# Attention keys turned and scored in groups of four column chunks instead of two

### What does this kernel compute?

```python
def xattn(query, key):
    a = jnp.einsum('bqd,bkd->bqk', query, key)
    e = jax.nn.softmax(a, axis=-1)
    return jnp.einsum('bqk,bkd->bqd', e, key)
...
x = x + xattn(layernorm(x), ctx)                 # no projections: the keys are also the values
x = x + attn(layernorm(x), Wq, bq, Wk, bk, Wv, bv)
x = x + ffn(layernorm(x), weight_q3, weight_ranges, bias)
```

### What was edited?

Pairs of chunks become groups of four. A group is one block of keys, half of the ring. The transposes run one group ahead of the scores, so a tile starts with a whole block turned ahead of the weighing of the tile before. The tokens `xn2` are turned ahead of the fourth group, and the projection stands ahead of the third group's scores. The waits on the ring count groups instead of pairs. Copies and matmuls are the same in number and size.

```diff
-PAIRS = DC // 2
-XN2_PAIR, PROJECT_PAIR = 3, 5
+GC = 4
+GROUPS = DC // GC
+XN2_GROUP, PROJECT_GROUP = 2, 2
...
-            def turn_pair(t, j):
-                s = slot_of(t, j // 2)
-                if j % 2 == 0:
-                    pe.wait_ge(keys_loaded[s], 64 * slot_use(t, j // 2))
-                for c in (2 * j, 2 * j + 1):
+            def turn_group(t, j):
+                s = slot_of(t, j)
+                pe.wait_ge(keys_loaded[s], 64 * slot_use(t, j))
+                for c in range(GC * j, GC * j + GC):
...
-            turn_pair(0, 0)
+            turn_group(0, 0)
             for t in range(NT):
-                turn_pair(t, 1)
-                for j in range(PAIRS):
-                    if j == XN2_PAIR and t >= 1:
+                for j in range(GROUPS):
+                    if j == XN2_GROUP and t >= 1:
                         turn_xn2(t - 1)
-                    if j + 2 < PAIRS:
-                        turn_pair(t, j + 2)
-                    if j == PROJECT_PAIR and t >= 1:
+                    if j + 1 < GROUPS:
+                        turn_group(t, j + 1)
+                    if j == PROJECT_GROUP and t >= 1:
                         project(t - 1)
-                    score_pair(t, j)
+                    score_group(t, j)
...
                 if t + 1 < NT:
                     turn_last(t + 1)
-                    turn_pair(t + 1, 0)
+                    turn_group(t + 1, 0)
...
-            def empty_pair(t, j):
-                if j % 2 == 0:
-                    place_last(t, j // 2)
-                if t >= 1 or j >= 4:
-                    act.wait_ge(pair_scored, PAIRS * t + j - 3)
-                for c in (2 * j, 2 * j + 1):
+            def empty_group(t, j):
+                place_last(t, j)
+                if t >= 1 or j >= 2:
+                    act.wait_ge(group_scored, GROUPS * t + j - 1)
+                for c in range(GC * j, GC * j + GC):
...
-                    if j == 4:
+                    if j == 2:
                         for u in own[:1]:
                             exp_slice(u)
```

More of the change, by code:

```diff
@@ L70, in tokens, with group @@
         order.extend((kind, t, u) for u in range(4))
-    def pair(t, j):
-        order.extend(("keys", t, c, h) for c in (2 * j, 2 * j + 1) for h in range(2))
+    def group(t, j):
+        order.extend(("keys", t, c, h) for c in range(GC * j, GC * j + GC) for h in range(2))
     def rows(t):
@@ L79, in turn_order @@
     order.append(("last", 0))
-    pair(0, 0)
+    group(0, 0)
     for t in range(NT):
-        pair(t, 1)
-        for j in range(PAIRS):
-            if j == XN2_PAIR and t >= 1:
+        for j in range(GROUPS):
+            if j == XN2_GROUP and t >= 1:
                 tokens("xn2", t - 1)
-            if j + 2 < PAIRS:
-                pair(t, j + 2)
+            if j + 1 < GROUPS:
+                group(t, j + 1)
         if t + 1 < NT:
@@ L92, in turn_order @@
             order.append(("last", t + 1))
-            pair(t + 1, 0)
+            group(t + 1, 0)
     rows(0)
@@ L237, in build @@
         last_placed = sem("last_placed")
-        pair_scored = sem("pair_scored")
+        group_scored = sem("group_scored")
         least_ready = sem("least_ready")
@@ L382, in _ @@
             load_x1(0)
-            sp.wait_ge(pair_scored, PAIRS * NT)
+            sp.wait_ge(group_scored, GROUPS * NT)
             for t in range(4):
@@ L437, in turn_pair, with score_group @@
                              [keys[:, s, 2 * h + b, k, c % 4 * P:(c % 4 + 1) * P] for b in range(2) for k in range(KC)])
-            def score_pair(t, j):
+            def score_group(t, j):
                 if j == 0:
@@ L443, in score_pair @@
                         pe.wait_ge(last_prob_ready, t)
-                if j % 2 == 0:
-                    pe.wait_ge(last_placed, 4 * t + j // 2 + 1)
-                pe.wait_ge(bank_copied, EMPTIED[TURN["keys", t, 2 * j + 1, 1]])
-                for c in (2 * j, 2 * j + 1):
+                pe.wait_ge(last_placed, GROUPS * t + j + 1)
+                pe.wait_ge(bank_copied, EMPTIED[TURN["keys", t, GC * j + GC - 1, 1]])
+                for c in range(GC * j, GC * j + GC):
                     for b in range(NB):
@@ L450, in score_pair @@
                                               ring[:, c % RING, b, :], start=(c == 0), stop=(c == DC - 1))
-                mm.then_inc(pair_scored, 1)
+                mm.then_inc(group_scored, 1)
             def project(t):
@@ L575, in place_last @@
                 if t >= 1 or d >= 2:
-                    act.wait_ge(pair_scored, PAIRS * t + 2 * d - 2)
+                    act.wait_ge(group_scored, GROUPS * t + d - 1)
                 act.wait_ge(bank_copied, EMPTIED[TURN["last", t]])
                 nc.scalar.copy(ring[:, first:first + 4, :, K - 1], klastT[:, d]).then_inc(last_placed, 1)
-            def empty_pair(t, j):
-                if j % 2 == 0:
-                    place_last(t, j // 2)
-                if t >= 1 or j >= 4:
-                    act.wait_ge(pair_scored, PAIRS * t + j - 3)
-                for c in (2 * j, 2 * j + 1):
+            def empty_group(t, j):
+                place_last(t, j)
+                if t >= 1 or j >= 2:
+                    act.wait_ge(group_scored, GROUPS * t + j - 1)
+                for c in range(GC * j, GC * j + GC):
                     for h in range(2):
@@ L628, in _ @@
             empty_last(0)
-            empty_pair(0, 0)
+            empty_group(0, 0)
             for t in range(NT):
                 own = SELF_PERIODS.get(t, ())
-                empty_pair(t, 1)
-                for j in range(PAIRS):
-                    if j == XN2_PAIR and t >= 1:
+                for j in range(GROUPS):
+                    if j == XN2_GROUP and t >= 1:
                         empty_tokens("xn2", t - 1, xn2T)
-                    if j + 2 < PAIRS:
-                        empty_pair(t, j + 2)
-                    if j == 4:
+                    if j + 1 < GROUPS:
+                        empty_group(t, j + 1)
+                    if j == 2:
                         for u in own[:1]:
@@ L644, in _ @@
                     empty_last(t + 1)
-                    empty_pair(t + 1, 0)
+                    empty_group(t + 1, 0)
                 for u in own[1:]:
@@ L706, in least @@
             def least(t):
-                dve.wait_ge(pair_scored, PAIRS * (t + 1))
+                dve.wait_ge(group_scored, GROUPS * (t + 1))
                 if t >= 1:
```

### Where does the old version spend its time?

How to read it: one execution, slowest core, us unless ns; L and a number is a source line. 1 busy time by engine, 2 the same in 40 slices (tenths; PEclk the granted TensorE clock), 3 DMA queues, 4 the chain that set the end, 5 groups by cost and what they waited for, 6 DMA issues and landing times.

```text
span 1553.5 us, 23648 instructions
## 1 busy us (share of the span) xinstructions
PE 1422.8 (92%) x9968; PEld 829.6 (53%) x9968; DVE 686.5 (44%) x908; ACT 501.6 (32%) x969; POOL 715.3 (46%) x547
## 2 busy tenths in 40 slices
PE   6349999999999999998587889999999999999998
PEld 5136666677666666665543444444444444444443
DVE  2933444444444444423754334554462444444310
ACT  5034555665566555544323311111111111010100
POOL 1002333434444343203775547777775676486500
PEclk9779999999999999999788989999999999999999
DMA  8997666677776766655512120111110111111000
GB/s 308 375 343 285 239 238 238 242 263 272 272 265 253 254 239 238 240 212 192 203 54 109 55 81 28 54 55 54 55 55 7 48 55 55 54 54 55 28 28 27
DMA packets 90841, 240.15 MB, mean 155 GB/s; under 512 B 12400, under 2 KB 12400, under 8 KB 78320
## 3 DMA queue, kind: packets, MB, share of 16 engines
q1 hardware_dynamic: 90736, 238.64, 41.4%
HBM read 205.06 MB, written 33.55 MB: 154 GB/s over the span
## 4 chain that ended last, share of the span: by engine, by line
PE 70%; POOL 11%; DVE 7%; DMA 4%; SPq 3%; ACT 3%; issue 2%; POOLq 0%; ACTq 0%
PE bank L411 20%; PE pv L502 10%; PE pv L503 10%; PE pv L504 10%; PE sums L449 7%; PE pv L480 6%; PE pv L460 5%; POOL prod L984 2%; POOL prod L980 2%; POOL prod L991 2%; SPq L307 1%; DMA arena<-L_attn_Wq 1%; POOL x_buf L1017 1%; POOL x_buf L1022 1%; PE pv L476 1%
## 5 line engine op out<-in xcount | busy, mean ns | idle before, releaser
L502 PE MATMUL pv<-arena,turned 128*128 128x512 f16 x1024 | 392.0, 383 | 6.7 <-DVE arena L807 4.2
L503 PE MATMUL pv<-arena,turned 128*128 128x512 f16 x1024 | 391.9, 383 | 0.0
L504 PE MATMUL pv<-arena,wqkv 128*128 128x512 f16 x1024 | 391.6, 382 | 0.0
L411 PE MATMUL bank<-ident,arena 128*128 128x128 f32 x2240 | 294.0, 283 | 71.2 <-DMA arena<-ctx 46.4
L562 ACT COPY arena<-bank 128x512 f32<-128x512 f32 x512 | 264.1, 613 | 180.7 <-PE bank L411 180.3
L411 PEld LDWEIGHTS bank<-ident,arena 128*128 128x128 f32 x2240 | 243.7, 142 | 137.6 <-DMA arena<-ctx 47.2
L991 POOL TENSOR_TENSOR prod<-prod,qkv 128x1024 f32<-128x1024 f32 x64 | 150.9, 2357 | 301.3 <-DVE den L765 301.3
L765 DVE TENSOR_REDUCE den<-prod 128x16 f32<-128x1024 f32 x64 | 77.9, 1217 | 250.4 <-ACT prod L592 250.4
L980 POOL TENSOR_TENSOR prod<-qkv 128x1024 f32<-128x1024 f32 x64 | 126.6, 1978 | 96.8 <-DVE top L757 96.8
L502 PEld LDWEIGHTS pv<-arena,turned 128*128 128x128 f16 x1024 | 101.0, 99 | 128.2 <-issue 7.1
L504 PEld LDWEIGHTS pv<-arena,wqkv 128*128 128x128 f16 x1024 | 101.0, 99 | 123.3 <-issue 4.3
(11 more groups left out here) (75 smaller groups left out, 1275.8 us busy)
## 6 DMA issues: line engine op xcount, KB each, us to landing
arena<-ctx SPq DMA_DIRECT2D x256, 512.0 KB, 10.8
x_buf<-x SPq DMA_DIRECT2D x16, 1024.0 KB, 4.8
arena<-L_attn_Wq SPq DMA_DIRECT2D x16, 1024.0 KB, 7.5
x_scratch<-x_buf SPq DMA_DIRECT2D x16, 1024.0 KB, 12.5
x_buf<-x_scratch SPq DMA_DIRECT2D x16, 1024.0 KB, 4.7
out<-x_buf SPq DMA_DIRECT2D x16, 1024.0 KB, 3.8
arena<-L_ffn_weight_q SPq DMA_DIRECT2D x12, 1024.0 KB, 6.2
xn<-L_ffn_weight_q SPq DMA_DIRECT2D x2, 1024.0 KB, 5.9
```

The lines of the kernel that those rows point to most:

```text
L411: mm = nc.tensor.transpose(bank[n % NBANK][:, j * P:(j + 1) * P], block_in, ident[:])
L502: nc.tensor.matmul(y, x_high[p][:, c, :], w_high[d][:, c, :], start=(c == 0), stop=False)
L503: nc.tensor.matmul(y, x_low[p][:, c, :], w_high[d][:, c, :], start=False, stop=False)
L504: mm = nc.tensor.matmul(y, x_small[p][:, c, :], w_low[d][:, c, :], start=False, stop=(c == DC - 1))
```

### How fast was the old version?

| | us |
|---|---|
| median of 3 runs | 1554.64 (1552.33 to 1560.44) |
| the profiled execution | 1555.3, span 1553.5 |
| TensorE busy | 1422.8 (92%) |
| ScalarE busy | 501.6 (32%) |
| TensorE waiting for keys, whole span | 46.4, of it 44.9 in one wait near 97 us |
| transposes of keys, busy | 294.0 |
| scores, busy | 130.9 |
| copies from the banks (ScalarE), busy | 264.1 |

### What was expected?

TensorE was taken to bound the attention tiles: 0.4 us saved by three joins, less joined-transpose and wait losses, nets about 0.15 us a tile, some 2 us over 15 tiles. Forecast 1552.5 us, between 1546 and 1560.

### What happened to the run time?

The kernel needs nearly the same time, 0.38% less.

The changed kernel took 1548.68 us in the median of 8 runs (1545.81 to 1553.25) against 1554.95 us before (1552.33 to 1560.44): ratio 0.9962, 95% interval 0.9944 to 0.9980. That is 6.3 us less: a small gain, but one clear of its interval.

A forecast was written before the change was run, and what follows sets the result against it.

The forecast's parts named there:

- What bounds the stage: Attention tiles: TensorE sets the pace, so the change is worth what it takes from TensorE's stretches, less any wait opened.
- A join of two score stretches saves 0.13 us: Scores in a steady tile: merging stretches saves about 0.13 us per join, three joins giving 0.4 us a tile.
- ScalarE keeps step with the turns: Copies out of banks: four take 2.06 us against 2.05 for four turns, so longer runs wait perhaps 0.15 us.
- The net of 0.15 us a tile, some 2 us: Steady attention tile: savings less losses leave about 0.15 us less per tile, over 15 tiles some 2 us.
- The loss: Longer transpose runs: four joins give back 0.1 to 0.25 us a tile, plus perhaps 0.15 us waiting at the query turns.
- The 4.10 us of a run of 32 transposes: Joined transposes on TensorE: 32 are busy for 4.10 us, while 16 alone take 1.98 us start to start.
- The keys land in time: Third key block: turned about 2.1 us earlier, at about 445.6, but lands near 442 to 443, so no wait.
- The slower kernel of 1584 us: Third key block lands late, so each of 14 tiles waits up to 2.1 us; slower was given 0.11.
- The rival that the gain is ScalarE's or the waits': Follow-up rivals: ScalarE's placing of the last key column, or TensorE's halved waits, brings the gain; 41.74 us with alternation back; no chance given.

### Why was the prediction right in its direction and range, and too small in its sum?

The main cause of the measured outcome (1554.95 to 1548.68 us, ratio 0.9962) is that a steady tile of the cross attention changes between transposes and scores and back three times instead of six. Each change there and back costs TensorE 0.29 us, and 0.38 us of the 0.86 saved is given back as longer waits for ScalarE's copies inside the longer runs of transposes. Net, a tile falls from 42.22 to 41.74 us. With the alternations alone put back in TensorE's program, the kernel took 1554.38 us and a tile 42.03; with alternation after every chunk, twelve changes a tile, 1574.11 us and 43.33.

- **What bounds the stage: right.** TensorE's stretches follow each other with one gap of 0.32 us a tile, the same in both kernels, and the tile shrank by what they lost.
- **A join of two score stretches saves 0.13 us: too small.** That was read from the score stretches alone: 1.00 us each from start to the next transpose, against 2.74 for three in one. It holds two of the four slow steps: from start to start, the first set of four scores takes 241 ns instead of 217, and a score to a transpose 311 instead of 197. A join also removes the slow step from transposes to scores before the stretch, 203 ns instead of 109, and the slow start of the transposes behind it, 165 from the first to the second instead of 109. Together that is 0.29 us, 0.86 for three joins where the sum had 0.4. The merged lines of a timeline hide this, since the cost lies on both sides of the boundary.
- **The steps go with a change of the array's shape.** The transposes use it as 128*128, the scores as 128*32. From the last transpose to the projection, also 128*128, it is 109 ns, just as between two transposes. From the projection into the scores it is 256 ns, where two projection matmuls are 163 apart, again 93 more. The Trainium skill, page "TensorEngine Tiling (Array Packing)", section "Tiling Modes", under "Key Properties", says: "Changing tiling mode (not just tile) drains the TensorE". The trace agrees: 203 ns where the mode changes, 109 where it does not. No run changed the shape alone, and the slow step of 165 ns from a first transpose to the second is not proper to it: in the kernel before it also stands behind a wait for a copy (446.147 to 446.311 us).
- **ScalarE keeps step with the turns: wrong.** The prediction set four copies (2.06 us) against four turns (2.05 us), a turn being the four transposes that fill a bank. Both are busy spans with the tail of the last instruction in them. A transpose starts every 109 ns, so a turn takes 0.44 us. Eight copies last 4.01 us, a single one 0.61, so a copy ends every (4.01 - 0.61) / 7 = 0.49 us. Three banks hide the difference for three turns; from the fourth turn of a run on, TensorE waits. What the steps inside the runs take over 109 ns comes to 1.07 us a tile before and 1.45 after. With half of each copy left out, it fell to 0.21 us in groups and 0.22 in pairs, and the two kernels then differed by 0.87 us a tile.
- **The net of 0.15 us a tile, some 2 us: three times too small.** It is the difference of two terms. The saving was sized at 0.4 us and measured 0.86. The loss was put at 0.25 to 0.40 us in all (0.1 to 0.25 for joining turns, 0.15 for a wait), of which the net takes the lower end, and it measured 0.38: near in size by luck, since ScalarE's pace, which makes it, was held to be no limit. The 0.48 us that came of it, over fourteen tiles, account for the measured 6.3 us. That the time lies in the range says little for the sum, as the range was 14 us wide.
- **The 4.10 us of a run of 32 transposes was no fair base.** The prediction took it as the price of joined transposes. In the kernel before, ScalarE placed the last key column amid those copies. With that step alone moved ahead in the old kernel the run took 4.00 us, the tile 42.12 and the whole 1554.11 us.
- **The keys land in time: right.** The third block of keys is turned some 2 us earlier after the weighing, and still keys are waited for only at the start, 47.2 us in two waits, against 46.4 before. The slower kernel of 1584 us, with a wait for keys in every tile, did not come about.
- **The rival that the gain is ScalarE's or the waits': fell.** The idle time of weight loads put down to ScalarE's copies dropped by 8.2 us over ten tiles, but with ScalarE's program as changed and TensorE alternating again only 0.19 of the 0.48 us a tile was left (42.03 us). Twice the scores' waits and increments, without alternation, left the tile at 41.74 us.

### What carries over to other kernels?

Where an engine alternates between two kinds of work, price a change from start to start of single instructions on both sides of the boundary, not from the busy time of the merged stretches. Compare producer and consumer by their paces inside a long run, not by the spans of short ones: a few buffers hide a slower consumer until the runs grow. Here the copies are what is left to gain from: with half of each copy left out, and with it the scores of half of the keys, the grouped kernel took 1530.31 us.

### What was unexpected of the hardware?

A change of TensorE between 128*128 transposes and 128*32 scores costs 0.29 us there and back at full granted clock, more than two and a half transposes, and none of it shows as idle time of the matmul engine. It fits eight kernels, these two and six variants, with three, six or twelve such changes a tile: the tile less 0.288 us for each change and less the waits for copies is 39.41 to 39.43 us in each.
